# Layer 1's softmax: the second half of each step's heads is shifted by ScalarE's bias, head by head, in place of one GpSimd subtraction

### What is the reference?

```python
def _L1_xattn_ref(q, k, v, w_q, w_k, w_v, w_out, mask):
    N_HEAD, D_MODEL, N_KV_GROUPS = 32, 512, 8
    D_HEAD = D_MODEL // N_HEAD
    ...
    scores = jnp.einsum('bghnd,bgsd->bghns', query, key) / D_HEAD ** 0.5
    scores = jnp.where(mask, scores, jnp.finfo(scores.dtype).min)
    attention = jax.nn.softmax(scores, axis=-1)
    out = jnp.einsum('bghns,bgsd->bghnd', attention, value)
    ...
    return out @ w_out.T
...
x = x + jnp.tanh(g_xattn[1]) * _L1_xattn_ref(_layernorm(x, axis=-1), ctx_4096, ctx_4096, ...)
```

### What was edited?

For the second half of the heads of each step, VectorE writes the negated maximum, GpSimd subtracts nothing, and ScalarE takes the exponent of the masked scores head by head, eight instructions of 128 columns, each with its head's negated maximum as the bias. ScalarE waits for VectorE's maximum there rather than for GpSimd. The first half stays as it was. The waits that guard the second use of a buffer are stated anew.

```diff
-            def shift1(k, half):
-                sc = heads1(scores1(k, half))
-                pool.wait_ge(s1_max, 2 * k + half + 1)
-                pool.tensor_tensor(sc, sc, max1[:, k % 2, 8 * half:8 * half + 8].unsqueeze(2).broadcast_to([P, 8, P]),
+            def shift1(k):
+                sc = heads1(scores1(k, 0))
+                pool.wait_ge(s1_max, 2 * k + 1)
+                pool.tensor_tensor(sc, sc, max1[:, k % 2, 0:8].unsqueeze(2).broadcast_to([P, 8, P]),
                                    ALU.subtract).then_inc(s1_sub, 1)
 
             for k in range(QUADS1 + 2):
                 if k < QUADS1:
-                    for half in range(2):
-                        shift1(k, half)
+                    shift1(k)
...
             def exp1(k, half):
-                act.wait_ge(s1_sub, 2 * k + half + 1)
-                act.activation(scores1(k, half), scores1(k, half), ACT.Exp).then_inc(s1_exp, 1)
+                if half == 0:
+                    act.wait_ge(s1_sub, k + 1)
+                    act.activation(scores1(k, 0), scores1(k, 0), ACT.Exp).then_inc(s1_exp, 1)
+                else:
+                    act.wait_ge(s1_max, 2 * k + 2)
+                    sc = heads1(scores1(k, 1))
+                    for head in range(8):
+                        ins = act.activation(sc[:, head, :], sc[:, head, :], ACT.Exp, bias=max1[:, k % 2, 8 + head:9 + head])
+                    ins.then_inc(s1_exp, 1)
...
             def maxima1(k, half):
                 dve.wait_ge(s1_add, 2 * k + half + 1)
                 if k >= 2:
-                    dve.wait_ge(s1_sub, 2 * (k - 2) + half + 1)
-                dve.tensor_reduce(max1[:, k % 2, 8 * half:8 * half + 8], heads1(scores1(k, half)), AX_X, ALU.max).then_inc(s1_max, 1)
+                    dve.wait_ge(s1_sub, k - 1)
+                    dve.wait_ge(s1_exp, 2 * (k - 2) + half + 1)
+                dve.tensor_reduce(max1[:, k % 2, 8 * half:8 * half + 8], heads1(scores1(k, half)), AX_X, ALU.max,
+                                  negate=half == 1).then_inc(s1_max, 1)
```

### What did one profiled run look like?

The page is one execution under the profiler, slowest core; times in us unless marked ns, Lnnn a source line. Parts: engine busy times, 40 slices in busy tenths (PEclk is TensorE's granted clock), DMA queues, the critical chain, the costliest instruction groups (busy, mean ns, idle before and its releaser), DMA issues.

```text
span 1089.3 us, 15737 instructions
## 1 busy us (share of the span) xinstructions
PE 1029.1 (94%) x5835; PEld 857.7 (79%) x5835; DVE 605.1 (56%) x1069; ACT 515.9 (47%) x1187; POOL 418.2 (38%) x334
## 2 busy tenths in 40 slices
PE   7999999999999999999999999989999888897498
PEld 5888878888888888888888888867878666675486
DVE  6722345555555555555555556855657578986543
ACT  4322355555555555555555545643132477776232
POOL 1400333333333333333333323644305377675254
PEclk9999999999999999999999999999999979998599
DMA  8836622222222222222222222421001111112220
GB/s 289 245 106 196 196 92 88 88 87 86 81 87 84 82 83 84 86 87 88 88 87 88 87 88 78 127 68 59 1 1 58 59 49 50 49 60 80 69 96 21
DMA packets 80698, 97.87 MB, mean 90 GB/s; under 512 B 8670, under 2 KB 43230, under 8 KB 80624
## 3 DMA queue, kind: packets, MB, share of 16 engines
q1 hardware_dynamic: 78224, 92.66, 27.2%
q0 software_dynamic: 2400, 4.21, 1.2%
HBM read 77.70 MB, written 22.81 MB: 92 GB/s over the span
## 4 chain that ended last, share of the span: by engine, by line
PE 83%; DVE 7%; issue 3%; ACT 3%; POOL 2%; DMA 2%; SPq 0%; POOLq 0%; DVEq 0%; ACTq 0%
PE PS L438 23%; PE PS L439 23%; PE PS L440 23%; PE PS L1687 5%; PE PS L1998 4%; DVE max L1443 2%; POOL work L792 1%; DVE work L1436 1%; PE PS L1861 1%; PE PS L1582 1%; PE PS L1874 1%; PE PS L1912 1%; PE PS L1977 1%; PE PS L1846 1%; DMA work<-in_ctxT 1%
## 5 line engine op out<-in xcount | busy, mean ns | idle before, releaser
L438 PE MATMUL PS<-arena 128*128 128x512 f32 (+1 forms) x1016 | 375.8, 370 | 16.3 <-DVE arena L1150 8.0
L440 PE MATMUL PS<-arena 128*128 128x512 f32 (+1 forms) x1016 | 371.1, 365 | 0.0
L439 PE MATMUL PS<-arena 128*128 128x512 f32 (+1 forms) x1000 | 365.1, 365 | 0.0
L730 POOL TENSOR_TENSOR work<-work,rinv 128x1024 f32<-128x1024 f32 x64 | 121.2, 1894 | 337.2 <-DVE rinv L1252 337.2
L438 PEld LDWEIGHTS PS<-arena 128*128 128x128 f32 x1016 | 193.0, 190 | 52.5 <-DVE arena L1150 9.5
L440 PEld LDWEIGHTS PS<-arena 128*128 128x128 f32 x1016 | 192.9, 190 | 31.1
L439 PEld LDWEIGHTS PS<-arena 128*128 128x128 f32 x1000 | 190.4, 190 | 28.3
L940 ACT ACTIVATE work<-PS,nmax 128x256 f32<-128x256 f32 x256 | 118.9, 469 | 67.7 <-DVE nmax L1236 67.7
L1236 DVE TENSOR_REDUCE nmax<-PS 128x2 f32<-128x512 f32 x128 | 87.7, 686 | 76.7 <-PE PS L440 76.7
L933 ACT CAST arena_end<-PS 128x512 fp32r<-128x512 f32 x64 | 37.5, 586 | 178.1 <-PE PS L440 178.1
L438 PE MATMUL PS<-arena,arena_end 128*128 128x512 f32 x264 | 108.9, 413 | 2.2 <-DVE arena_end L1245 1.5
(11 more groups left out here) (171 smaller groups left out, 1337.5 us busy)
## 6 DMA issues: line engine op xcount, KB each, us to landing
arena<-Kscr SPq DMA_DIRECT2D x64, 256.0 KB, 3.0
arena<-Vscr SPq DMA_DIRECT2D x64, 256.0 KB, 2.6
raw<-in_Wq SPq DMA_DIRECT2D x32, 256.0 KB, 3.6
Kscr<-arena SPq DMA_DIRECT2D x32, 256.0 KB, 2.8
Vscr<-arena SPq DMA_DIRECT2D x32, 256.0 KB, 2.9
raw<-in_Wo SPq DMA_DIRECT2D x32, 256.0 KB, 3.6
raw<-in_expertT SPq DMA_DIRECT2D x32, 256.0 KB, 2.8
XR<-XW SPq DMA_DIRECT2D x8, 257.0 KB, 4.0
```

The lines of the kernel that those rows point to most:

```text
L438: pe.matmul(acc, w[0], m[0], start=first, stop=False)
L439: pe.matmul(acc, w[0], m[1], start=False, stop=False)
L440: return pe.matmul(acc, w[1], m[0], start=False, stop=last)
L730: pool.tensor_tensor(pr, pr, rinv[:, c % 2, :].unsqueeze(2).broadcast_to([P, QUAD, KEYS]), ALU.mult).then_inc(p_norm, 1)
```

### How long did it take before?

| | |
|---|---|
| median of 3 runs | 1090.65 us (1090.33 to 1091.06) |
| profiled execution, its own time | 1091.01 us |
| its span | 1089.3 us |
| TensorE busy (matmul) | 1029.1 us, 94% |
| VectorE busy | 605.1 us, 56% |
| ScalarE busy | 515.9 us, 47% |
| GpSimd busy | 418.2 us, 38% |
| mean granted TensorE clock | 0.978 |
| in 920 to 950 us: TensorE, VectorE, ScalarE, GpSimd busy | 27.20, 26.15, 22.82, 21.74 us of 30 |

### What was predicted before the run?

It took layer 1's attention to be bound by a loop through every engine, ScalarE's in-order exponents included. 6.4 us for eight even steps less about 1 us in the first steps, stated as +5.5, gave 1096.0 us, range 1091.5 to 1104.

### Faster or slower?

Change in run time: +1.9%.

The kernel after took 1112.18 us (median of 4 runs, 1109.76 to 1112.62) against 1090.86 us before: a ratio of 1.0189, 95% interval 1.0171 to 1.0207. It is 21.3 us slower; the forecast was 1096.0 us, in a range of 1091.5 to 1104.

What follows compares the result with a forecast made beforehand.

Steps and rivals of the forecast that it cites:

- the direction: Whole kernel: slower at a chance of 0.74, same 0.14, faster 0.12.
- TensorE's clock: Layer 1's attention: the prediction named no change of this clock and gave it no time.
- The even steps: Layer 1's even steps: exponent begins only about 0.1 us earlier, its lengthening moves the loop; +0.9 less 0.1 us each.
- The length of eight exponents: ScalarE, second half of heads: eight of 128 columns take 1.5 to 2.6 us, likeliest 2.0, for one at 1.06.
- The slack of odd steps: Layer 1's odd steps: 1.5 us between ScalarE's first copy and TensorE's transposes should take the exponent's extra time.
- The gain in the first steps: Layer 1's first steps, without the later tasks: may give back about 1 us where the subtraction was waited for.
- 6.4 less 1: Layer 1's attention: eight even steps at 0.8 us cost 6.4 us; the first steps may give back about 1.

### Why was the prediction wrong: the direction held, the size was a quarter?

The main cause is the splitting of one exponent into eight on ScalarE, which works in order inside the loop that sets the pace. With the change kept whole but one 1024-column exponent (with a bias) in place of eight of 128, the kernel took 1088.54 us, less than the 1091.73 us before it; with eight it took 1112.18. The rest of the change is worth 3 us of gain; the splitting costs more than 20. Three steps of the prediction failed: it priced eight exponents at 2.0 us where they took 2.44, it put the odd steps' cost at nothing where they cost 0.84 us a pair of steps, and it put TensorE's clock at nothing where its falls cost 7.3 us.

**The even steps: the mechanism right, the start a little off.** The prediction said that without GpSimd's subtraction the second half's exponent can begin only 0.1 us earlier, since ScalarE itself is just coming free from a copy, and that what lengthens the exponent then moves the loop. The lengthening came through whole: a pair took 17.45 us with the change and 16.16 us with eight exponents in odd steps alone, 1.29 us apart, and eight took 1.28 us longer than one exponent with a bias (2.44 against 1.16). The start came 0.23 us earlier: the exponent began 0.11 us ahead of the copy's end with the change, and 0.12 us behind it before. So even steps cost 1.38 - 0.23 = 1.15 us a pair against the kernel before, where the prediction had 0.8.

**The length of eight exponents: too small.** The prediction put 0.28 to 0.36 us on one, the lower end from instructions without a bias, the upper from an exponent of 256 columns, and 2.0 us on eight. One took 0.392 and eight took 2.44 us, 1.38 more than the single one rather than 0.9. The overlap of 0.1 us was right. The stated range for eight, 1.5 to 2.6 us, holds the 2.44, but its upper end doesn't come out of the 0.36: eight of these less seven overlaps are 2.2 us. A row of the kernel before warned that an instruction without a bias is no measure for one that reads a bias column: ScalarE's normalisation, 512 columns with a bias and a scale column, took 0.80 us where a conversion of as many took 0.61. In the single exponent of 1024 columns the bias column cost 0.10 us (1.160 against 1.063). Added to the prediction's 0.28 for 128 columns it gives an estimate of 0.38, near the 0.392; no run had eight pieces without a bias. The Trainium skill's "ScalarE: Activation LUTs", section "What ACT_TABLE_LOAD costs", gives 280 ns and 0.833 ns a column for an instruction with a bias column and 93 ns of overlap. An estimate by that page is 387 ns for one and 8 x 294 + 93 = 2.44 us for eight; both measurements agree with it.

**The slack of odd steps: wrong.** The prediction saw 1.5 us between the copies and TensorE's transposes and let it absorb the odd steps' longer exponent. That slack is there, but another way leads out of the same exponent. ScalarE's next instruction is an expert weight's conversion (L1042); GpSimd waits for it, and its own part (L767) stands ahead of the next step's subtraction (L792). The timeline of the kernel before shows how little lay there:

```profile
927.34 0.61 ACT L1042 CAST arena<-raw 128x512 fp32r<-128x512 f32 x1
...
928.03 1.31 POOL L767 TENSOR_TENSOR arena<-raw,arena 128x512 fp32r<-128x512 f32 x1 [2.55 <-ACT arena L1042]
...
929.29 1.90 POOL L792 TENSOR_TENSOR work<-work,max 128x1024 f32<-128x1024 f32 x1
...
931.74 1.07 ACT L1066 ACTIVATE work<-work 128x1024 f32<-128x1024 f32 x1
```

The subtraction ends at 931.19 and its exponent starts at 931.74, so 0.55 us were free, and 1.38 - 0.55 = 0.83 us had to come through. Measured alone it was 0.84 us: a pair took 16.16 us with eight exponents in odd steps, and 15.32 us with one exponent with a bias in every step. (Between these two the lengthening is 1.28 us and the free time 0.45, which again leaves 0.83.) Even and odd steps together make 1.15 + 0.84 = 1.99 us a pair, and the trace has 2.00 (17.45 against 15.45).

**TensorE's clock: left out.** The prediction has no term for it. A loop of 17.45 instead of 15.45 us with the same matmuls leaves TensorE idle for longer: from 910 to 970 us it was busy for 53.38 us before and for 49.18 after. Behind two waits (busy 2.10 of 4.70 us and 1.26 of 3.00) its granted clock fell to 0.50, for some 10 us each time. With eight matmuls that no result needs in every such wait from step 5 on, the clock stayed at 1.00 there and the kernel took 1104.93 us, 7.3 less, at the same length of the loop (17.46 us). In the four pairs ahead of the first fall TensorE was busy for the same 2.10 of 4.70 us and the clock stayed at 1.00, so why it fell behind the fifth stays open.

**The gain in the first steps: outweighed, and its size not shown.** The prediction let the missing subtraction give back about 1 us there. With one 1024-column exponent with a bias in every step, steps 0 to 6 take 2.7 us less than before; with eight they take 4.4 us more than that, hence the 1.7 us lost against before. TensorE's clock was at 0.50 in these steps for about 14 us of the kernel before, 7 us of the kernel with one exponent and 10 us of the change, so neither figure is the subtraction's or the exponent's alone.

The prediction's own terms, 6.4 less 1, add up to 5.4 us rather than the 5.5 it states. The sum as measured: 1.7 us in steps 0 to 6, 2.0 us a pair in the next three, then, from step 12 to the last projection's split, 4.4 us at full clock (46.21 us in the kernel with extra matmuls in TensorE's waits against 41.82 before) and 7.3 for the clock: 19.4 us in the stage. Behind it 0.7 us are saved. A further 2.4 us of the two traces' difference arise before step 0, where the clock falls near 138 us in after's trace and not in the trace of before. The change doesn't act there, and a fall at the same place is in the traces of all four other kernels measured, the fastest too; whether it belongs to the change stays open.

### What carries over to other kernels?

When one instruction is split into many, take the piece's price from a row with the same operands (a bias column is not free), and count it on the engine that takes the work over: eight exponents of 128 columns with a bias cost 2.44 us where one of 1024 cost 1.06. Slack behind a lengthened instruction is the least over all ways that lead out of it, the side tasks next in its engine's order among them, and not the slack towards the consumer that one has in mind. Where a loop gets longer and TensorE has the same matmuls in it, its waits grow, and the forecast needs a term for the clock falling behind them; that price here was 7.3 us of 21.

### What was not expected of the hardware?

Once steps took the longer time, the clock fell late: pairs of steps with the same 17.45 us and the same wait (2.10 us busy of 4.70) ran at 1.00 from 890 to 976 us, and only behind the fifth such wait did it fall, and then once more, for some 10 us each. Work that no result needs made the kernel faster by 7.3 us. And the price of the longer exponent depended on what stood beside it: with GpSimd's subtraction kept, the split cost 28.5 us, and the clock fell already from step 5 on (a mean of 0.80 over 910 to 970 us, where the change had 1.00).
